# Triple sums in four row strips of the array, formed in quads of groups that alternate with halves of the contraction

## What was changed

The block-diagonal tiles go. Each example's triple sums are formed by matmuls over its own 32 partitions (a row strip of the array, given by `tile_position`), with 128 weight columns and 32 streamed columns, into a PSUM bank of its own. A chunk is formed in two quads of four groups; all three kinds of sum of a quad lie in the same four banks. The copies from PSUM are divided anew: ScalarE takes the lower 64 partitions (`save_low`), VectorE the upper 64 (`save_high`), a quad at a time; chunk 0 is saved by ScalarE alone. The contraction is cut into two halves, which stand between the quads, and the order of chunks summed and of tower steps is new. The ids are reordered on the way in to suit.

```diff
-        stems = sbuf("stems", [P, SLOTS, GC, SIDE])
-        blocks = sbuf("blocks", [P, SLOTS, GC, Q, F])
+        stems = sbuf("stems", [P, SLOTS, GC, P])
...
+        NEAR_COL, FAR_COL, WIDE_COL = (n * QUAD * F for n in range(3))
+        def quad_sums(col):
+            return psum[:, 0:Q, col:col + QUAD * F].rearrange("p q (n h) -> p h q n", h=F)
...
-            nc.vector.memset(blocks[:, :, :, :, :], 0.0).then_inc(blocks_cleared, 1)
...
+            def save_high(c, quad):
...
+                dve.wait_ge(quad_formed, c * QPC + quad + 1)
+                nc.vector.tensor_copy(quad_of(near_t[c % KEPT], quad)[SIDE:P], near_sums[SIDE:P])
+                nc.vector.tensor_copy(quad_of(far_t[c % KEPT], quad)[SIDE:P], far_sums[SIDE:P, 0:HALF])
+                squares = quad_of(square_t[c % KEPT], quad)
+                for k in range(F // F4):
+                    last = nc.vector.tensor_copy(squares[k * F:(k + 1) * F],
+                                                 wide_sums[SIDE:SIDE + F, k * F4:(k + 1) * F4])
+                last.then_inc(high_saved, 1)
...
-            for c in range(3, NC):
-                save_far(c - 1)
+            for c in range(EARLY, NC):
                 turn_rows(c)
                 form_products(c)
-            save_far(NC - 1)
+                for quad in range(QPC):
+                    save_high(c, quad)
...
+            def save_low(c, quad):
...
+                act.wait_ge(quad_formed, c * QPC + quad + 1)
+                nc.scalar.copy(quad_of(near_t[c % KEPT], quad)[0:SIDE], near_sums[0:SIDE])
+                nc.scalar.copy(quad_of(far_t[c % KEPT], quad)[0:SIDE], far_sums[0:SIDE, HALF:F])
+                fields = quad_of(field_t[c % KEPT], quad)
+                for k in range(F // F4):
+                    last = nc.scalar.copy(fields[k * F:(k + 1) * F], wide_sums[0:F, k * F4:(k + 1) * F4])
+                last.then_inc(low_saved, 1)
...
-            def form_chunk(c):
...
+            def form_quad(c, quad):
+                slot = c % SLOTS
+                pe.wait_ge(squares_ready, c + 1)
                 pe.wait_ge(products_ready, c + 1)
+                before = c * QPC + quad
+                if before:
+                    pe.wait_ge(low_saved, before)
+                    if before > QPC:
+                        pe.wait_ge(high_saved, before - QPC)
                 for n in range(QUAD):
+                    g = quad * QUAD + n
+                    for q in range(Q):
+                        own = slice(q * D, (q + 1) * D)
+                        mm(psum[:, q, FAR_COL + n * F:FAR_COL + (n + 1) * F], pairs[own, slot, g, NEAR:PAIRS],
+                           stems[own, slot, g, 0:F], start=True, stop=True, tile_position=(q * D, 0))
+                    for q in range(Q):
+                        own = slice(q * D, (q + 1) * D)
+                        mm(psum[:, q, WIDE_COL + n * F:WIDE_COL + (n + 1) * F], stems[own, slot, g, :],
+                           stems[own, slot, g, 0:F], start=True, stop=True, tile_position=(q * D, 0))
+                    for q in range(Q):
+                        own = slice(q * D, (q + 1) * D)
+                        last = mm(psum[:, q, NEAR_COL + n * F:NEAR_COL + (n + 1) * F], pairs[own, slot, g, 0:NEAR],
+                                  stems[own, slot, g, 0:F], start=True, stop=True, tile_position=(q * D, 0))
+                last.then_inc(quad_formed, 1)
...
+            for c in range(EARLY, NC):
+                first, last = chunks_summed(c)
+                t, step = tower_turn(c)
+                form_quad(c, 0)
+                if c == NC - 1:
+                    add_parts(c - 1)
+                    tower_step(2, T - 2)
+                elif first:
+                    add_parts(first - 1)
+                if last > first:
+                    sum_chunk(first, (0,) if last == first + 1 else (0, 1))
+                form_quad(c, 1)
+                if last == first + 1:
+                    sum_chunk(first, (1,))
+                if min(t, step) >= 0 and c < NC - 1:
                     tower_step(step, t)
+                if last > first + 1:
+                    add_parts(last - 2)
+                    sum_chunk(last - 1)
             sum_chunk(NC - 1)
             add_parts(NC - 1)
```

More of the change, by code:

```diff
@@ L30 @@
 LW = SQ + CROSS + HALF + SQ
-WIDE = F + HALF
 SIDE = P // 2
@@ L119, in build, with quad_of @@
         psum = ctx.enter_context(nc.psum_tensor("psum", [P, 8, BANK], FP32))
-        near_bank = [psum[:, n, :].rearrange("p (x h) -> p h x", h=F) for n in range(QPC)]
-        far_bank = psum[:, 2, :].rearrange("p (x h) -> p h x", h=HALF)
-        wide_bank = psum[:, 3, :].rearrange("p (x r f) -> p r f x", r=F // F4, f=F4)
+        NEAR_COL, FAR_COL, WIDE_COL = (n * QUAD * F for n in range(3))
+        def quad_sums(col):
+            return psum[:, 0:Q, col:col + QUAD * F].rearrange("p q (n h) -> p h q n", h=F)
+        near_sums, far_sums, wide_sums = (quad_sums(col) for col in (NEAR_COL, FAR_COL, WIDE_COL))
+        def quad_of(sums, quad):
+            return sums[:, :, quad * QUAD * Q:(quad + 1) * QUAD * Q].rearrange("p h (q n) -> p h q n", q=Q)
         ps_parts = psum[:, 4, 0:2 * J].rearrange("p (k j) -> p k j", k=2)
@@ L168, in build @@
         fold_ready = sem("fold_ready")
-        blocks_cleared = sem("blocks_cleared")
         stems_cleared = sem("stems_cleared")
@@ L173, in build @@
         stems_ready = sem("stems_ready")
-        blocks_ready = sem("blocks_ready")
+        squares_ready = sem("squares_ready")
         products_ready = sem("products_ready")
@@ L197, in build @@
         v_added = sem("v_added")
[L198 to L204, removed]
+        quad_formed = sem("quad_formed")
+        low_saved = sem("low_saved")
+        high_saved = sem("high_saved")
         parts_summed = sem("parts_summed")
@@ L222, in build, with chunks_summed, tower_turn @@
         STARTS = [start_row[:, :, f] for f in range(F)]
+        EARLY, CAUGHT_UP = 3, 6
+        def chunks_summed(c):
+            if c < CAUGHT_UP:
+                return max(2 * (c - EARLY) - 1, 0), 2 * (c - EARLY) + 1
+            if c < NC - 2:
+                return c - 1, c
+            return (c - 1, c + 1) if c == NC - 2 else (c, c)
+        def tower_turn(c):
+            return divmod(c - CAUGHT_UP, 3) if c < 3 * CT else (T - 2, c - 3 * CT - 1)
         def v_bank(n):
@@ L286, in _ @@
             nc.vector.tensor_scalar(idx[:, :], ids_sb[:, :], ps_start, None, ALU.add).then_inc(idx_ready, 1)
-            nc.vector.memset(stems[:, :, :, WIDE:SIDE], 0.0).then_inc(stems_cleared, 1)
+            nc.vector.memset(stems[:, :, :, F:SIDE], 0.0)
+            nc.vector.memset(stems[:, :, :, SIDE + HALF:P], 0.0).then_inc(stems_cleared, 1)
             dve.wait_ge(w0_turned, 2)
@@ L391, in turn_rows @@
                     dve.wait_ge(products_ready, c - SLOTS + 1)
-                    dve.wait_ge(blocks_ready, c - SLOTS + 1)
-                    dve.wait_ge(near_formed, (c - SLOTS + 1) * QPC)
+                    dve.wait_ge(squares_ready, c - SLOTS + 1)
+                    dve.wait_ge(quad_formed, (c - SLOTS + 1) * QPC)
                 nc.vector.transpose(stems[:, c % SLOTS, :, 0:F], rows[:, c % CT, :]).then_inc(stems_ready, 1)
@@ L415, in form_products @@
                 last.then_inc(products_ready, 1)
-            def save_far(c):
+            def save_high(c, quad):
                 if c >= KEPT:
                     dve.wait_ge(parts_summed, c - KEPT + 1)
[L421 to L429, removed]
+                dve.wait_ge(quad_formed, c * QPC + quad + 1)
[6 more added lines that the diff above has]
+                last.then_inc(high_saved, 1)
             turn_rows(0)
@@ L448, in _, with form_squares @@
             add_own_squares()
-            save_far(0)
             turn_rows(2)
             form_products(2)
-            save_far(1)
-            for k in range(NN):
-                add_moved(k)
-            for c in range(3, NC):
-                save_far(c - 1)
+            for quad in range(QPC):
+                save_high(1, quad)
+            for quad in range(QPC):
+                for k in range(quad * NN // QPC, (quad + 1) * NN // QPC):
+                    add_moved(k)
+                save_high(2, quad)
+            for c in range(EARLY, NC):
                 turn_rows(c)
                 form_products(c)
-            save_far(NC - 1)
+                for quad in range(QPC):
+                    save_high(c, quad)
         @block.scalar
         def _(act):
-            def form_blocks(c):
+            def form_squares(c):
                 act.wait_ge(stems_ready, c + 1)
                 if c >= SLOTS:
-                    act.wait_ge(near_formed, (c - SLOTS + 1) * QPC)
+                    act.wait_ge(quad_formed, (c - SLOTS + 1) * QPC)
+                if c == 0:
+                    act.wait_ge(stems_cleared, 1)
                 slot = c % SLOTS
                 fields = stems[:, slot, :, 0:F]
```

(136 more changed lines are left out.)

## The program it belongs to

```python
e = stack([tbl_f[ids[:, f]] for f in range(32)], axis=1)      # 512 x 32 x 32
x, res = e, []
for W in (W0, W1):                                            # (32*32, 128), (32*128, 128)
    z = einsum('bhd,bmd->bhmd', e, x).reshape(b, n * prev, 32)
    x = einsum('bpd,pj->bjd', z, W)
    res.append(x)
z = sum(concatenate(res, axis=1), axis=-1)                    # 512 x 256
h = concatenate([z, dense_ctx], axis=1)
h = maximum(h @ W_top1 + b_top1, 0)
h = maximum(h @ W_top2 + b_top2, 0)
y = h @ W_top3                                                # 512 x 1
```

## Baseline

| What | Value |
|---|---|
| Time, median of 3 runs (lowest to highest) | 208.17 us (206.94 to 210.88) |
| Profiled execution, its time and its span | 209.35 us, 207.6 us |
| TensorE matmuls, busy | 193.7 us (93%), 3462 records |
| TensorE weight loads, busy | 168.0 us (81%) |
| VectorE, busy | 132.0 us (64%) |
| ScalarE, busy | 118.2 us (57%) |
| GpSimd, busy | 133.4 us (64%), of it 132.2 us in 128 gathers |
| Mean granted clock of TensorE | 0.984 of full speed |

### One profiled run, no edit

The page is one execution under the profiler, slowest core; times in us unless marked ns, Lnnn a source line. Parts: engine busy times, 40 slices in busy tenths (PEclk is TensorE's granted clock), DMA queues, the critical chain, the costliest instruction groups (busy, mean ns, idle before and its releaser), DMA issues.

```text
span 207.6 us, 8073 instructions
## 1 busy us (share of the span) xinstructions
PE 193.7 (93%) x3462; PEld 168.0 (81%) x3462; DVE 132.0 (64%) x444; ACT 118.2 (57%) x327; POOL 133.4 (64%) x150
## 2 busy tenths in 40 slices
PE   2899999988799999999999999999999979999895
PEld 1555554677788999989999999999999979989784
DVE  6611999999897978776338478782939565604000
ACT  2246878788337758655448476582938666054222
POOL 3777797987777777777777777777777776000000
PEclk9999999999699999999999999999999999999979
DMA  5997000000000110011011010111110011000000
GB/s 134 287 244 207 13 3 13 6 11 16 13 17 16 18 17 16 13 19 16 13 18 19 16 16 16 16 18 17 16 16 17 13 18 19 3 3 3 3 0 0
DMA packets 12487, 6.95 MB, mean 33 GB/s; under 512 B 3346, under 2 KB 12178, under 8 KB 12452
## 3 DMA queue, kind: packets, MB, share of 16 engines
q1 hardware_dynamic: 8356, 4.33, 8.7%
q0 software_dynamic: 4096, 2.11, 6.7%
HBM read 6.43 MB, written 0.00 MB: 31 GB/s over the span
## 4 chain that ended last, share of the span: by engine, by line
POOL 59%; issue 19%; PE 16%; ACT 2%; DVE 1%; DMA 1%; POOLq 1%
POOL rows L272 59%; PE psum L603 16%; DMA rows<-in_rows,idx 1%; ACT blocks L479 1%; POOLq L51 1%; DVE blocks L282 0%; ACT left_space L516 0%; DVE dense_t L283 0%; DVE start_row L280 0%; DVE stems L394 0%; ACT left_space L506 0%; ACT left_space L595 0%; DVE idx L286 0%; ACT pairs L472 0%; ACT y_row L598 0%
## 5 line engine op out<-in xcount | busy, mean ns | idle before, releaser
L272 POOL DMA_INDIRECT rows<-in_rows,idx x128 | 132.2, 1033 | 41.4 <-issue 38.7
L603 PE MATMUL psum<-blocks,pairs 128*64 128x64 f32 (+1 forms) x768 | 51.3, 244 | 2.2 <-issue 1.9
L603 PEld LDWEIGHTS psum<-blocks,pairs 128*64 128x64 f32 (+1 forms) x768 | 46.2, 156 | 8.6 <-issue 7.6
L493 ACT COPY w_sb<-psum 32x128 f32<-32x128 f32 x64 | 16.4, 257 | 16.9 <-PE psum L603 16.2
L479 ACT COPY blocks<-stems 32x256 f32<-32x256 f32 x64 | 25.6, 399 | 0.6
L493 ACT COPY left_space<-psum 32x128 f32<-32x128 f32 x64 | 16.4, 257 | 14.7 <-PE psum L603 14.1
L603 PE MATMUL psum<-w_rest,w_sb 128*128 128x400 f32 x64 | 23.5, 532 | 1.0 <-DVE w_rest L299 1.0
L406 DVE TENSOR_TENSOR pairs<-psum,stems 128x224 f32<-128x224 f32 (+6 forms) x112 | 23.9, 284 | 0.5
L603 PEld LDWEIGHTS psum<-w_rest,w_sb 128*128 128x128 f32 x64 | 12.9, 203 | 11.5 <-issue 2.5
L422 DVE COPY left_space<-psum 128x512 f32<-128x512 f32 x8 | 5.5, 692 | 25.2 <-PE psum L603 25.2
L603 PE MATMUL psum<-left_space,top 128*128 128x128 f32 (+1 forms) x144 | 20.2, 296 | 0.6 <-ACT left_space L516 0.3
(11 more groups left out here) (80 smaller groups left out, 240.4 us busy)
## 6 DMA issues: line engine op xcount, KB each, us to landing
w_sb<-in_L_rec_W SPq DMA_DIRECT2D x4, 512.0 KB, 7.0
rows<-in_rows,idx POOLq DMA_INDIRECT x128, 2.4
top<-in_W_top SPq DMA_DIRECT2D x2, 512.0 KB
w_space<-in_L_rec_W SPq DMA_DIRECT2D x2, 256.0 KB, 3.6
w_sb<-in_L_rec_W SPq DMA_DIRECT2D x4, 128.0 KB, 5.6
ids_sb<-in_ids SPq DMA_DIRECT2D x1, 64.0 KB, 1.9
dense<-in_dense_ctx SPq DMA_DIRECT2D x1, 32.0 KB, 3.5
top_ctx<-in_W_top SPq DMA_DIRECT2D x1, 32.0 KB
```

The source lines that it names most:

```text
L272: pool.indirect_dma_start(rows[:, c % CT, j * D:(j + 1) * D], None, table, bass.IndirectOffsetOnAxis(idx[:, g:g + 1], 0)).then_inc(gathere ...
L493: last = nc.scalar.copy(square_t[c % KEPT][k * F:(k + 1) * F, :, side * X // 2:(side + 1) * X // 2], wide_bank[side * SIDE + F:(side + 1) ...
L603: return nc.tensor.matmul(*args, **kw)
```

## Measured

| | Kernel before | Kernel after |
|---|---|---|
| Median time | 208.06 us | 343.63 us |
| Lowest to highest | 206.94 to 210.88 us | 334.56 to 350.18 us |
| Span of the profiled execution | 207.6 us | 348.4 us |
| Mean granted clock of TensorE, by execution | 0.984 (profiled) | 0.735 to 0.764 |

The ratio is 1.62 (95% interval 1.604 to 1.646), taken from the two executions at 334.56 and 338.47 us; the profiled execution of after is one of the longer two, so its stretches are a few per cent long. The kernel became slower, as forecast, and by much more than forecast.

The account below looks back on a forecast made before the run. A loop across engines was taken to pace the chunk loop, 13.8 us a chunk: thirteen chunks from 62.7 end at 242, last sums and tower add 14, whole sums about 5, giving 261 us, range 236 to 290.

Parts of the forecast that it names:

- Weight loads as the pace of a quad: Forming a quad on TensorE: 96 loads of 128 columns, not cut by the change, 28 ns each at best, 2.7 us.
- The chain of a chunk: Chunk loop: 3.5 us turning and products, two quads of 2.7 and saves of 2.3, 0.3 handover: 13.8 us, over 9.5.
- The clock: TensorE forming quads: the best case, 28 ns a record and 2.7 us a quad, used throughout, with no clock term.
- The start of the loop and the whole sums: Chunk loop: thirteen chunks counted from 62.7 us, the turn of chunk 3; whole sums between quads add about 5 us.
- The way to the other side: Quads: a 32-row load costs a quarter, a quad takes 0.8 us, gathers pace the loop, 201 us; chance of faster 0.10.

## Afterwards

### Why the prediction was wrong in size

**The main cause.** The kernel is slower because VectorE now waits twice a chunk for a whole quad (turn, products, wait, save, wait, save), and because forming a quad is paced by weight loads that the change did not shrink. With the clock nearly restored, by streaming 128 columns in place of 32, an undisturbed chunk of that chain took 14.47 us and the kernel 302.6 us, still 95 us over the kernel before, nearly all of it in the loop (79 us) and ahead of it (14 us). An undisturbed chunk of the kernel before took 8.1 us. Of the 6.4 us between, 4.9 are waits for TensorE (6.4 us in place of 1.5) and 1.4 are saves (4.5 in place of 3.1). The rest, some 34 us up to the 334.6 and 338.5 us of the changed kernel, is the granted clock: 0.76 after the change and 0.94 with 128 streamed columns.

**Weight loads as the pace of a quad: right.** The prediction took the time between loads of 128 columns, 0.113 us, divided by four strips, and came to 28 ns a record and 2.7 us a quad. At the full clock a quad took 2.9 us from its first start to its last end, and with loads of half the columns 1.5 us. The Trainium skill (TensorE: Matmul & The Clock Gate, LDWEIGHTS (loading the stationary operand)) says that a load's time goes by its columns and not by its rows; the traces agree: half the columns halved the quad's time, and in the kernel before a load of 17 rows took 186 ns and one of 128 rows 192 ns. The same page of the Trainium skill (The mechanism) says that loads overlap with matmuls in flight only where the row group differs; the traces agree in so far as the strips came 28 ns apart where loads over all rows came 113 ns apart.

**The chain of a chunk: right.** The prediction added turning, two quads and two saves up to 13.8 us a chunk, and 14.47 us was measured with 128 streamed columns where the clock was full and no whole sum stood between the quads. One sentence ahead of it was wrong, that before the change VectorE went straight on to the next chunk while TensorE formed the sums. In the kernel before, too, VectorE saves a chunk ahead of turning the next, and chunks 3 to 6 were turned 8.1 us apart (62.69, 70.76, 78.85, 87.03). Between the first two of these, in the kernel before:

```profile
67.48 0.69 DVE L422 COPY w_space<-psum 128x512 f32<-128x512 f32 x1 [1.29 <-PE psum L603]
68.36 2.37 DVE L426 COPY w_sb<-psum 32x128 f32<-32x128 f32 x8 [0.18 <-PE psum L603]
70.76 0.45 DVE L394 STREAM_TRANSPOSE stems<-rows 128x256 f32<-128x256 f32 x1
```

That loop was short enough for the gathers to hold four of the later turns back, by 0.6 to 2.0 us. The sum did not use the sentence.

**The clock: the step that failed.** "With four row strips loading at once that is 28 ns a record at best, 2.7 us a quad": the prediction used the best for every quad and had no term for the clock, which was 0.984 before the change. On average a record took 56 ns in the profiled execution, and a quad at half clock 5.3 us. In 5 of the 18 falls of the clock in the loop TensorE had no idle time in the stretch before. The mean clock came back to 0.94 when the strips streamed 128 columns, and stayed at 0.77 when only their order changed. Idle time has a part in it too: the other 13 falls ended stretches with some, and the kernel before, given 6.5 us more of VectorE work a chunk, ran at 0.886. How the fall divides between the two in the changed kernel isn't settled; with the waits left in place, the streamed columns made the difference between 0.76 and 0.94. The clock alone does not bring the time into the forecast range of 236 to 290 us, since 302.6 us is still above it; the next terms failed as well.

**The start of the loop and the whole sums: too low.** The prediction kept 62.7 us for the turn of chunk 3 from the kernel before. It came at 83.6 us in the profiled execution and still at 76.3 with 128 streamed columns, because VectorE already saves chunks 1 and 2 by quads: between the turns of chunks 2 and 3 it waits 2.9, 3.2, 1.9 and 1.8 us for the four of them. Whole sums between quads (contractions of a chunk not cut in halves) were given 5 us in all; with 128 streamed columns chunks 3 to 5 took 16.8, 18.5 and 19.2 us, 11 us over three of 14.47. A part of that is clock, which was 0.80, 0.82 and 0.91 in these three.

Put together, in us of the spans; the third column is the changed kernel with its kinds of sum in another order, 336.07 us, whose execution is nearer to the 334.6 and 338.5 us than the profiled one of the second column:

| | Forecast | After | Other order alone | With 128 streamed columns |
|---|---|---|---|---|
| Turn of chunk 3 | 62.7 | 83.6 | 83.0 | 76.3 |
| Twelve chunks, to the turn of chunk 15 | 12 x 13.8 + 5 = 170.6 | 229.2 | 219.0 | 193.1 |
| From there to the end | 13.8 + 14 = 27.8 | 35.6 | 32.3 | 31.7 |
| Sum | 261 | 348.4 | 334.3 | 301.2 |

Of the 73 us from the forecast to the third column, 33 go when the strips stream 128 columns, and 40 stay: 13.6 of them the start, 22.5 the loop and 3.9 the end. The 40 still hold some clock, which is 0.92 in the loop of the last column.

**The way to the other side**, that a load of 32 rows costs a quarter and the kernel takes 201 us, did not happen: a quad took 2.9 us at full clock and not 0.8, since in each strip loads of 32 rows followed each other every 4 x 28 = 112 ns, as loads over all rows do.

### What to carry to other kernels

Packing small contractions into strips of rows saves streamed columns; where each product brings its own weights, count the columns of the weight loads first, because here they stayed. A tuned loop's engines hide behind one another, so a change that splits a stage into steps that each wait for a copy has to be summed along the whole loop, from turn to turn, and not engine by engine. And a sum made of durations at the full clock should carry a second value at half clock wherever the change makes TensorE's products short.

### What the runs showed of the hardware

- Busy share and granted clock can go opposite ways: in the loop the clock was 0.75 at 88% busy with strips that stream 32 columns and 0.92 at 82% with 128 streamed columns. Products over all rows, with idle time added, had 0.84 at 70%. More streaming of the same data, useless to the result, made the kernel 34 us quicker.
- Four strips of 32 rows load their weights side by side: 28 ns a record for loads of 128 columns and some 15 ns for 64 (96 records starting within 1.4 us), against 113 ns for loads over all 128 rows.
- Hiding 3.5 us of VectorE work a chunk gave 20 us at the restored clock (302.6 to 282.3 us) but only about 8 us at the low one (334.6 and 338.5 against 327.8 and 329.8). TensorE itself was by then busy for 91% of the loop, at a clock of 0.75.
